# Quartered diagonal blocks, an earlier third block of lead, and another order in the last sums

## The diff under test

In the diagonal blocks of the groups 2 to 5 (steps 16, 17, 27 and 28 of a layer), the first two tiles of keys meet only the first 256 queries. The quarter left out is the mirror image of the lower left quarter, which is now transposed (128x1024 instead of 128x2048) and enters as turned sums of two tiles by 256 columns. The third block of lead starts at step 3 instead of 8. In `last_sums`, the block's own direct sums of both halves come first, and the turned sums of both halves after them.

```diff
+QUARTERED = [step for step, (a, g) in enumerate(BLOCKS) if a == g and COLUMNS <= g < GROUPS - COLUMNS]
+TURNED = [step for step, (a, g) in enumerate(BLOCKS) if a != g or step in QUARTERED]
+HALF_BANK = BANK // 2
+HALF_TILES = STEP_TILES // 2
+QUARTER = HALF_TILES * HALF_BANK
+QUARTERED_COLS = PCOLS - QUARTER
-AHEAD, MORE_AHEAD = 2, 8
+AHEAD, MORE_AHEAD = 2, 3
...
+def columns_of(step, tile):
+
+    return HALF_BANK if step in QUARTERED and tile < HALF_TILES else BANK
...
+def made_cols(step):
+    return slice(0, QUARTERED_COLS if step in QUARTERED else PCOLS)
...
+                    run = QUARTER // QUADS if step in QUARTERED else BANK
                     for q in range(QUADS):
-                        sp.dma_start(Pt[slot][:, q * BANK:(q + 1) * BANK],
...
+                        sp.dma_start(Pt[slot][:, q * run:(q + 1) * run],
...
+                    cols = made_cols(step)
+                    nc.scalar.activation(Pp[at % P_SLOTS][:, cols], Rr[at % R_SLOTS][:, cols], ACT.Square).then_inc(sq_done, 1)
...
+                    tiles, first = (HALF_TILES, QUARTER) if step in QUARTERED else (STEP_TILES, 0)
+                    squares = tiles * tiles * 128
...
-                        keys = XS[:, j * 128:(j + 1) * 128]
-                        mm(PS[:, bank, :], keys, XS[:, queries], start=True, stop=False)
-                        ins = mm(PS[:, bank, :], keys, XR[:, queries], start=False, stop=True)
+                        keys, cols = XS[:, j * 128:(j + 1) * 128], columns_of(step, jj)
+                        queries = slice(g * BANK, g * BANK + cols)
+                        mm(PS[:, bank, 0:cols], keys, XS[:, queries], start=True, stop=False)
+                        ins = mm(PS[:, bank, 0:cols], keys, XR[:, queries], start=False, stop=True)
...
+                    tiles = HALF_TILES if step in QUARTERED else STEP_TILES
+                    cols = slice(BANK - tiles * 128, BANK)
+                    for jj in range(tiles):
                         half, tile = values_of(g, jj)
...
                 def last_sums():
...
-                    wait_turned(pe, n)
                     wait_bank("turned", turned_step, LAST_TO)
                     wait_squared(pe, layer, step)
                     pe.wait_ge(relu_done, (layer + 1) * STEPS * 2)
+                    for bank, cols in zip(LAST_BANKS, WITHIN_HALVES):
+                        for jj in range(STEP_TILES):
+                            half, tile = values_of(BLOCKS[step][0], jj)
+                            ins = mm(PS[half_of(jj % 2), bank, cols], TW[:, half, tile, :],
+                                     Pp[at % P_SLOTS][:, jj * BANK + cols.start:jj * BANK + cols.stop], start=(jj < 2),
+                                     stop=False)
+                    ins.then_inc(pv_done, 1)
+                    wait_turned(pe, n)
                     tiles = BANK // HALVES // 128
                     for half_bank, (bank, cols) in enumerate(zip(LAST_BANKS, WITHIN_HALVES)):
...
-                        if half_bank:
-                            ins.then_inc(turned_used, 1)
-                        for jj in range(STEP_TILES):
-                            half, tile = values_of(BLOCKS[step][0], jj)
-                            ins = mm(PS[half_of(jj % 2), bank, cols], TW[:, half, tile, :],
-                                     Pp[at % P_SLOTS][:, jj * BANK + cols.start:jj * BANK + cols.stop], start=False,
-                                     stop=(jj >= STEP_TILES - 2))
-                        ins.then_inc(pv_done if half_bank else last_half_summed, 1)
+                                     start=False, stop=(jj >= STEP_TILES - 2))
+                        ins.then_inc(turned_used if half_bank else last_half_summed, 1)
```

More of the change, by code:

```diff
@@ L73 @@
 STEPS = len(BLOCKS)
-TURNED = [step for step, (a, g) in enumerate(BLOCKS) if a != g]
-AHEAD, MORE_AHEAD = 2, 8
+QUARTERED = [step for step, (a, g) in enumerate(BLOCKS) if a == g and COLUMNS <= g < GROUPS - COLUMNS]
[5 more added lines that the diff above has]
+AHEAD, MORE_AHEAD = 2, 3
 TURN_LAG = 2
@@ L83, in is_turned, with tiles_of @@
 def is_turned(step):
-    return 0 <= step < STEPS and BLOCKS[step][0] != BLOCKS[step][1]
+    return step in TURNED
+def columns_of(step, tile):
+    return HALF_BANK if step in QUARTERED and tile < HALF_TILES else BANK
+def tiles_of(weights, step, e):
+    if step not in QUARTERED:
+        return weights[:, e * 2 * BANK:(e + 1) * 2 * BANK].rearrange("p (z c n) -> p z c n", z=HALF_TILES, c=2)
+    if e == 0:
+        return weights[:, 0:QUARTER].rearrange("p (z c n) -> p z c n", z=HALF_TILES, c=1)
+    return weights[:, QUARTER:QUARTERED_COLS].rearrange("p (c z n) -> p z c n", z=HALF_TILES, c=2)
+def made_cols(step):
+    return slice(0, QUARTERED_COLS if step in QUARTERED else PCOLS)
 def turned_before(step):
@@ L402, in _ @@
                     sp.wait_ge(quads_turned, n + 1)
+                    run = QUARTER // QUADS if step in QUARTERED else BANK
                     for q in range(QUADS):
-                        sp.dma_start(Pt[slot][:, q * BANK:(q + 1) * BANK],
-                                     Pq[n % Q_SLOTS][q * QUAD:(q + 1) * QUAD, :].rearrange("r (b n) -> r b n", b=QUADS)
-                                     ).then_inc(turned[slot], 16)
+                        sp.dma_start(Pt[slot][:, q * run:(q + 1) * run],
+                                     Pq[n % Q_SLOTS][q * QUAD:(q + 1) * QUAD, 0:QUADS * run].rearrange(
+                                         "r (b n) -> r b n", b=QUADS)).then_inc(turned[slot], 16)
             for n in range(OWN):
@@ L523, in relu @@
                         act.wait_ge(s_ready, at * 2 + e + 1)
-                        nc.scalar.activation(Rr[at % R_SLOTS][:, e * 2 * BANK:(e + 1) * 2 * BANK],
-                                             PS[:, bank:bank + 2, :].rearrange("p z n -> p (z n)"),
+                        cols = columns_of(step, e * HALF_TILES)
+                        nc.scalar.activation(tiles_of(Rr[at % R_SLOTS], step, e),
+                                             PS[:, bank:bank + 2, 0:cols].rearrange("p z (c n) -> p z c n", n=HALF_BANK),
                                              ACT.Relu, scale=RELU_SCALE).then_inc(relu_done, 1)
@@ L532, in square @@
                         wait_weights_used(act, *divmod(at - P_SLOTS, STEPS))
-                    nc.scalar.activation(Pp[at % P_SLOTS], Rr[at % R_SLOTS], ACT.Square).then_inc(sq_done, 1)
+                    cols = made_cols(step)
+                    nc.scalar.activation(Pp[at % P_SLOTS][:, cols], Rr[at % R_SLOTS][:, cols], ACT.Square).then_inc(sq_done, 1)
                 for i in range(CHUNKS - 1):
@@ L725, in turn_quads @@
                         wait_turned(dve, n - Q_SLOTS)
+                    tiles, first = (HALF_TILES, QUARTER) if step in QUARTERED else (STEP_TILES, 0)
+                    squares = tiles * tiles * 128
                     nc.vector.transpose(
-                        Pq[n % Q_SLOTS].rearrange("p (b j k r) -> p k j b r", b=QUADS, j=STEP_TILES, k=STEP_TILES),
-                        Pp[at % P_SLOTS].rearrange("p (k j r b) -> p k j b r", k=STEP_TILES, j=STEP_TILES, b=QUADS)
+                        Pq[n % Q_SLOTS][:, 0:squares].rearrange("p (b j k r) -> p k j b r", b=QUADS, j=tiles, k=tiles),
+                        Pp[at % P_SLOTS][:, first:first + squares].rearrange("p (k j r b) -> p k j b r", k=tiles, j=tiles,
+                                                                             b=QUADS)
                     ).then_inc(quads_turned, 1)
@@ L735, in whole_square @@
                         wait_weights_used(dve, *divmod(at - P_SLOTS, STEPS))
-                    relu = Rr[at % R_SLOTS]
-                    nc.vector.tensor_tensor(Pp[at % P_SLOTS], relu, relu, ALU.mult).then_inc(whole_ready, 1)
+                    cols = made_cols(step)
+                    relu = Rr[at % R_SLOTS][:, cols]
+                    nc.vector.tensor_tensor(Pp[at % P_SLOTS][:, cols], relu, relu, ALU.mult).then_inc(whole_ready, 1)
                 def add_to_image(group, bank, freed, part, within=slice(0, BANK)):
@@ L771, in add_last_halves @@
                         else:
-                            wait_summed(dve, layer, LAST_TO)
+                            dve.wait_ge(turned_used, (layer + 1) * len(TURNED))
                         for part in range(2):
@@ L967, in similarities @@
                     a, g = BLOCKS[step]
-                    queries, at = chunk(g), layer * STEPS + step
+                    at = layer * STEPS + step
                     if step == FIRST_KEYS[a]:
@@ L1018, in weighted_sums @@
                     first, last = FIRST_SUM[to] == ("direct", step), LAST_SUM[to] == ("direct", step)
-                    for jj in range(STEP_TILES):
+                    for nth, jj in enumerate([2, 3, 0, 1] if step in QUARTERED else range(STEP_TILES)):
                         half, tile = values_of(a, jj)
```

(26 more changed lines are left out.)

## What the kernel has to compute

```python
def _L1_conv_ref(x, W):                      # _L2_conv_ref is the same
    t = jnp.einsum('bhwc,cd->bhwd', x, W).reshape(B, hw, C)
    xf = x.reshape(B, hw, C)
    inv_norm = jax.lax.rsqrt(jnp.maximum(jnp.sum(xf * xf, axis=-1, keepdims=True), EPS))
    xn = xf * inv_norm
    sim = jnp.einsum('bic,bjc->bij', xn, xn)
    sim = jnp.power(jax.nn.relu(sim), GAMMA)     # GAMMA = 2
    y = jnp.einsum('bij,bjc->bic', sim, t)
    return y.reshape(B, H, Wd, C)
...
x = x + _L0_conv_ref(_gn(x), L0_conv_kernel, L0_conv_bias)   # 3x3 convolution
x = x + _L1_conv_ref(_gn(x), L1_conv_W)
x = x + _L2_conv_ref(_gn(x), L2_conv_W)
x = x + _L3_conv_ref(_gn(x), ...)            # gated 4-tap convolution along the tokens
```

## The kernel as it stood

| | before |
|---|---|
| median time | 454.6 us |
| profiled execution | 454.73 us, span of its slowest core 452.5 us |
| TensorE busy | 429.3 us, 95% |
| VectorE busy | 351.8 us, 78% |
| ScalarE busy | 296.8 us, 66% |
| transpose of 128x2048 on VectorE (L726) | 56 times, 225.4 us, mean 4078 ns |
| granted TensorE clock of the slowest core | 0.980 |
| transfers of the turned blocks | 224 issues of 256 KB, 4.7 us to landing |

### One profiled run, no edit

The page is one execution under the profiler, slowest core; times in us unless marked ns, Lnnn a source line. Parts: engine busy times, 40 slices in busy tenths (PEclk is TensorE's granted clock), DMA queues, the critical chain, the costliest instruction groups (busy, mean ns, idle before and its releaser), DMA issues.

```text
span 452.5 us, 5535 instructions; the slowest of 8 cores (447.4 to 452.5 us)
## 1 busy us (share of the span) xinstructions
PE 429.3 (95%) x2104; PEld 171.1 (38%) x2104; DVE 351.8 (78%) x297; ACT 296.8 (66%) x276; POOL 32.1 (7%) x38
## 2 busy tenths in 40 slices
PE   6989979999999999999999979999999999999986
PEld 6577223333333333333276223333333333333273
DVE  3777764899977898588978764999967898588964
ACT  1426856886777877778436856886777877778433
POOL 4202700000000000000002700000000000000010
PEclk8889989999999999999999989999999999999999
DMA  7400384888972888728800393898972889628801
GB/s 202 137 1 13 72 190 102 194 208 213 211 184 34 216 211 223 154 41 222 198 6 13 72 212 78 194 221 207 208 181 35 218 215 213 156 44 218 197 6 25
DMA packets 37433, 65.00 MB, mean 144 GB/s; under 512 B 4832, under 2 KB 7200, under 8 KB 37408
## 3 DMA queue, kind: packets, MB, share of 16 engines
q1 hardware_dynamic: 37408, 64.66, 60.7%
HBM read 3.83 MB, written 0.26 MB: 9 GB/s over the span
## 4 chain that ended last, share of the span: by engine, by line
PE 78%; DVE 6%; DMA 6%; ACT 5%; SPq 2%; issue 2%; DVEq 0%; ACTq 0%
PE PS L1021 22%; PE PS L1039 21%; PE PS L990 12%; PE PS L991 11%; DMA turned_P<-Pq 4%; DVE Pq L726 4%; PE PS L840 3%; PE PS L876 2%; ACT R L524 2%; SPq L404 2%; PE PS L917 2%; DMA X<-in_x_dram 1%; ACT P L533 1%; PE PS L1093 1%; PE PS L1057 1%
## 5 line engine op out<-in xcount | busy, mean ns | idle before, releaser
L726 DVE STREAM_TRANSPOSE Pq<-P 128x2048 f32<-128x2048 f32 x56 | 225.4, 4078 | 41.7 <-ACT P L533 37.4
L524 ACT ACTIVATE R<-PS 128x1024 f32<-128x1024 f32 x144 | 140.1, 1024 | 89.0 <-PE PS L991 88.8
L1021 PE MATMUL PS<-P,TW 128*64 128x512 f32 x560 | 133.8, 599 | 1.5 <-DVE P L737 1.5
L533 ACT ACTIVATE P<-R 128x2048 f32<-128x2048 f32 x70 | 133.7, 1913 | 0.0
L990 PE MATMUL PS<-XS 128*128 128x512 f16 x288 | 109.9, 382 | 2.6 <-ACT R L524 2.2
L1039 PE MATMUL PS<-turned_P,TW 128*64 128x512 f32 x432 | 106.8, 616 | 5.3 <-DMA turned_P<-Pq 5.3
L991 PE MATMUL PS<-XR,XS 128*128 128x512 f16 x288 | 109.3, 380 | 0.0
L745 DVE SCALAR_TENSOR_TENSOR X<-PS,y_unscale,X 64x512 f32<-64x512 f32 (+1 forms) x84 | 60.9, 725 | 29.4 <-PE PS L1039 19.9
L1021 PEld LDWEIGHTS PS<-P,TW 128*64 128x64 f32 x560 | 39.3, 138 | 80.9 <-issue 78.4
L990 PEld LDWEIGHTS PS<-XS 128*128 128x128 f16 x288 | 27.9, 97 | 84.9 <-issue 49.3
L1039 PEld LDWEIGHTS PS<-turned_P,TW 128*64 128x64 f32 x432 | 26.8, 138 | 60.7 <-issue 52.4
(11 more groups left out here) (110 smaller groups left out, 174.8 us busy)
## 6 DMA issues: line engine op xcount, KB each, us to landing
turned_P<-Pq SPq DMA_DIRECT2D x224, 256.0 KB, 4.7
turned_P<-in_strips_dram SPq DMA_DIRECT2D x3, 512.0 KB, 11.0
XR<-XS SPq DMA_DIRECT2D x20, 64.0 KB, 2.0
X<-in_x_dram SPq DMA_DIRECT2D x4, 256.0 KB, 4.1
turned_P<-in_strips_dram SPq DMA_DIRECT2D x1, 640.0 KB, 8.8
XS<-XR SPq DMA_DIRECT2D x8, 64.0 KB, 2.0
out_dram<-X SPq DMA_DIRECT2D x4, 64.0 KB, 2.0
placed<-in_placed_dram SPq DMA_DIRECT2D x1, 224.5 KB, 9.4
```

The costliest lines, as they stand in the source:

```text
L524: nc.scalar.activation(Rr[at % R_SLOTS][:, e * 2 * BANK:(e + 1) * 2 * BANK], PS[:, bank:bank + 2, :].rearrange("p z n -> p (z n)"), ACT.Re ...
L533: nc.scalar.activation(Pp[at % P_SLOTS], Rr[at % R_SLOTS], ACT.Square).then_inc(sq_done, 1)
L726: nc.vector.transpose(Pq[n % Q_SLOTS].rearrange("p (b j k r) -> p k j b r", b=QUADS, j=STEP_TILES, k=STEP_TILES), Pp[at % P_SLOTS].rearran ...
L1021: ins = mm(PS[half_of(jj % 2), Y_BANKS[g % len(Y_BANKS)], :], TW[:, half, tile, :], Pp[at % P_SLOTS][:, jj * BANK:(jj + 1) * BANK], start= ...
```

## A guess before measuring

The prediction took TensorE to bound the blocks once under way. 454.6 - 7.8 (lead) - 2.8 (quarters) - 1.6 (last sums) = 442.4, with a little lost to new waits 443.0 us, between 440.0 and 447.5.

## Measured

Faster: a run takes 2.9% less time than it did.

The changed kernel takes 441.26 us (median of 4 runs, 440.37 to 441.38) against 454.33 us for the kernel before (median of 4 runs of the same comparison): 13.1 us less, a ratio of 0.9706 with a 95% interval from 0.9685 to 0.9727. The profiled execution took 441.35 us.

A forecast was written before the change was run, and what follows sets the result against it.

The forecast's parts named there:

- The lead: Third block of lead moved into the first turned-transfer wait: 1.8 + 1.5 + 0.6 us per layer, 7.8 us in all.
- The clock: Behind the first turned-transfer wait: the remaining 0.8 us should not drop TensorE's clock, saving about 1.5; if it drops, 446 us.
- The quarters: Diagonal blocks: 0.45 us of products saved, about 0.1 us for a group change; 0.35 us for 8 blocks, 2.8 us.
- What VectorE and the queue gain: Added transposes in the diagonal blocks: VectorE gains 16 us, the queue 4 MB, both expected hidden.
- The way to a slower kernel: Full stretches: added transposes and transfers not hidden, TensorE waits for all 16 us, about 459 us; chance of slower 0.03.
- The last sums: Layer end: own part fills a wait of about 1.6 us, image additions follow; 0.8 us a layer, 1.6 us.
- A little lost to new waits: Whole kernel, place not named: new waits raise the summed 442.4 us to 443.0 us.

## Review

### Why the prediction was right

The forecast was 443.0 us with a range from 440.0 to 447.5; the time is 441.26 us, 13.1 us less than before. The main cause is the block of similarities that now runs in step 3, while TensorE would wait for the first transposed block to land. With that block one step later, at step 4, the kernel took 445.9 us on the slowest of the four cores that were compared, against 438.9 us with it at step 3, so this one step is worth 7.0 of the 13.3 us that the whole change is worth there. The forecast was 1.7 us too high, since it put the two smaller parts too low and took 0.6 us off the gain for new waits, as told below.

- **The lead, forecast 7.8 us.** The argument was that in each layer 1.83 us of products move into a wait of 2.65 us, that about 0.6 us of waits on ScalarE go, and that 1.5 us of half clock behind the wait are avoided. Measured: 7.0 us by starting the lead at step 8 again (445.9 us), and 7.5 us by the stretch from the direct sums of step 0 to those of step 9 on core 6, both layers together. On a core whose clock never dipped in the kernel before (core 1) that stretch fell from 48.6 to 46.2 us and from 48.8 to 46.2 in the two layers, 2.4 to 2.7 us: 1.83 us of it is the moved work, 0.4 us a wait on ScalarE that stood at step 8, and the rest, 0.1 to 0.4 us, was not traced. On core 6 in the first layer it fell by 3.8 us; the difference is the clock. The waits on ScalarE did not shrink in the list (2.2 us before, 2.0 after): the one of 0.41 us at step 8 became one of 0.31 us in step 3 (core 6), where the transfer's wait covers it.
- **The clock.** It was right that what is left of the wait (0.35 and 0.70 us in the two layers of core 6, where some 0.8 was forecast) does not lower it: after the change no core shows a dip in either layer there. The forecast took the dip of the one core that it had read for that of all. In the kernel before it fell on four cores of eight in the first layer and on seven in the second. The slowest cores were among them, so nearly the full 1.5 us a layer counted in the time.
- **The quarters, forecast 2.8 us.** Each quartered block was to save 0.45 us of similarities, less 0.1 us for one more change of the group of products. Right in kind, and a sixth too small: the first layer saves 0.42 us for each of its four blocks (1.68 us), where 0.35 was forecast, which is 3.4 us for two layers. The term that failed is the change of group put at 0.1 us. A quartered direct step (130.80 to 135.79, 4.99 us) saves 0.43 against 5.42, a step that makes quartered similarities saves as much, and a step with the added turned sums (140.78 to 144.91) takes 4.13 instead of 3.70, 0.43 more: no charge is left. In the second layer of core 6 the stretch fell by 1.90 us. There four of the eight cores of the kernel before waited 0.25 to 0.85 us for a transfer ahead of the turned sums of step 34, and after the change none does; no run shows why. With all diagonal blocks whole the kernel took 443.4 us against 438.9.
- **What VectorE and the queue gain.** The forecast said 8 transposes of half size, 16 us, and 4 MB; they are a quarter of the size, 1,102 ns each, 8.6 us, and 2 MB. This error did not matter, since the work is hidden, and that is luck in part: no run shows whether 16 us and 4 MB would have been hidden too. TensorE takes 122.90 us from step 9 to step 34 in every core of the profiled execution and in both layers, without a wait. The way to a slower kernel that the forecast named, TensorE waiting for all of the added transposes (459 us), did not come about.
- **The last sums, forecast 1.6 us.** Measured: 2.5 us with the old order put back in the changed kernel, and 2.3 us by the stretch from the direct sums of step 34 to the next normalisation on core 6, both layers together. In the first layer the wait of 1.65 us goes, and the stretch falls by 1.14 us. The forecast of 0.8 us a layer gave VectorE too much: its additions of the second half of the columns now follow those of the first without a pause, and TensorE then waits for the statistics (0.4 us), but only about 0.5 us of the 1.65 is lost.
- **"A little lost to new waits", 0.6 us.** TensorE's list has one new kind of wait, for VectorE's statistics at the end of each layer, 0.4 and 0.2 us on core 6. It lies inside the stretch of the last sums, whose 2.3 us is what is left after it, so nothing more is to be taken off.

On the pace that these sums rest on: after the change, core 6 starts six products of 512 columns from 66.76 to 68.06 us, 0.217 us apart. The Trainium skill, "TensorE: Matmul & The Clock Gate", section "Wait — 56ns, not 53.3ns?", gives 215.7 ns from start to start for 512 columns at full clock. The trace agrees, as far as times to 0.01 us can tell.

On the clock: in the first layer of the kernel before, the turned sums behind the wait took 3.4 to 3.6 us instead of 1.94 on the four cores that dipped. On core 6 the granted clock from 63 to 65 us was 0.50, the lower of the two levels (1.2 GHz), and it is 1.00 there after the change. With the extra block at step 8 again, but with eight products that nothing reads in the place of the wait, no core of the four compared dipped behind that wait in either layer; without these products one did in the first layer and three in the second. The granted clock of core 0 from 250 to 270 us was 1.00 with them and 0.91 without. The Trainium skill, "TensorE: Matmul & The Clock Gate", section "What's actually happening", says that the gate sets the clock by how busy the engine has been recently. These runs agree.

### What to carry to other kernels

Where an engine waits for one transfer at the start of a loop and is full afterwards, moving one block of later work into that wait is worth the block, the waits that the block had where it stood, and whatever the clock loses behind the wait; one step later was worth nothing here (445.9 us, as with five steps later). Where one operand of a sum comes late, sum first what is already there. On a symmetric matrix a mirrored quarter saves the bounding engine its products as long as the engines that mirror it have room in those steps, and that room is read from the windows of that stretch. That it runs out otherwise is an argument; in these runs it did not.

### What the runs showed that was not expected

The same wait lowers the clock on one core and not on the next, in one execution. Timelines of the kernel before at step 3, cores 0, 2 and 3 in this order:

```profile
62.63 1.94 PE L1039 MATMUL PS<-turned_P,TW 128*64 128x512 f32 x8 [2.63 <-DMA turned_P<-Pq]
63.28 3.46 PE L1039 MATMUL PS<-turned_P,TW 128*64 128x512 f32 x8 [2.71 <-DMA turned_P<-Pq]
61.41 3.59 PE L1039 MATMUL PS<-turned_P,TW 128*64 128x512 f32 x8 [2.40 <-DMA turned_P<-Pq]
```

Core 0 waits 2.63 us and keeps its clock, core 3 waits 2.40 us and loses it. One core's trace does not tell the price of such a wait; the metric is the slowest core, and four of the eight cores dipped in the first layer and seven in the second, so the price is near that of a core that dips.

With the extra block at step 8 again, eight products that nothing reads kept the clock up in the wait, but in the first layer the transfer that TensorE waited for came 0.4 to 1.3 us later on all four cores (8.1 to 8.5 us instead of 7.2 to 7.7 from the first issue to the first turned sums). It was the last of its four quarters, which landed 2.0 us behind the third instead of 1.1 to 1.6. No run shows why.
